# A gated attention and feed-forward kernel: lead-in in two-part waves, stacks from two queues, down matrix unscaled

## Chip, cores and metric
One core of one Trainium2 chip. The metric is device time of one execution in microseconds (us), the median of three runs.

## What is computed
x and ctx are 16 x 128 x 256 (batch, channel, position). Cut to what matters, with H = 16 groups of NH = 8 heads and fp32 throughout:

```python
def xattn(v, k, bias, c):            # v = layernorm(x), c = ctx, both as (B, H, NH, L)
    kv = v[:, :, :, None, :] * c[:, :, None, :, :]
    y = causal_conv(kv, k)           # by FFT, one filter k[h] of length L for each group h
    y = y + kv * bias
    return einsum('bhijl,bhil->bhjl', y, c)

def ffn(x):
    g = (x @ gate_w.T) * gate_s      # 256 -> 704, ternary weights
    u = (x @ up_w.T) * up_s
    return ((silu(g) * u) @ down_w.T) * down_s

x = x + tanh(g_xattn) * xattn(layernorm(x), k, bias, ctx)
out = x + tanh(g_ffn) * ffn(layernorm(x))
```

## The kernel before
A tile h is one of 16 groups: 128 rows (8 heads x 16 batches) of 256 positions. The convolution is done as attention: for each tile, TensorE multiplies v and c for all pairs of positions (scores, PSUM tile g_ps), the result is multiplied by a Toeplitz matrix of the filter (a mask, tile A), and a second product with c transposed (mix, PSUM tile out_ps) gives the sum. v and c are split into a high part that ScalarE rounds and a low part that is the rest; SP's queue copies three of these parts each into stacks v_stk and c_stk (stack_v, stack_c), so that one product has three terms on its rows. A stack has DEEP = 3 slots.

The scores of a tile come in three waves (w = 0, 1, 2) of four row groups. One wave fills g_ps, four banks of 512 columns; mask_most on VectorE (L774 to L784) masks three of them in one instruction, while take_quarter on ScalarE (L542) copies the fourth to Gs and mask_quarter on GpSimd (L381) masks that. The next wave's scores wait for both, mask_most and the copy (L957, L958).

The bias term is sum_skip on TensorE (L1006, of vbc, which GpSimd makes in skip_terms and ScalarE's times_bias prepares), skip_product on VectorE and add_skip on GpSimd. residual1 gives x1, statistics2, center2, normalize2 its norm, turn_x transposes it, and xT_high and xT_low split it for the feed-forward part. That part works on pairs of tiles: unit(pair, u) on TensorE (L1026) for six slices u of 128 hidden columns in the PSUM tile unit_ps, silu on ScalarE, times_up on VectorE, then down (L1041), residual2 and store. unit(0, u) for u >= 2 waits for times_up(0, u - 2) by h_ready.

Each engine runs a list in an order written by hand. Steps 0 to 3 (EARLY = 3) are written out one call after the other, the steps k = 4 to 19 are a loop; in step k the scores of tile k, the mix of tile k - 1, and units of a pair are done. The weights come in during steps 1 to 3: wgu is loaded by SP and split by gate_up_high (ScalarE) and gate_up_low (VectorE) in five portions; wd is loaded (L307 to L310) with its scales wd_s, which ScalarE multiplies by tanh(g_ffn); scale_down (L397) multiplies wd by them on GpSimd, six times. SP's list has the loads load_xc(h) (x and c rows of tile h), load_rest(h) (c transposed and the Toeplitz matrix) and the stacks, and each waiting entry holds all behind it. All engines' lists run strictly in order.

In the lead-in, tiles 0 to 2 are normalised by VectorE (early_normalize1, L769, one instruction), later ones by ScalarE in two (center1, normalize1), between which GpSimd gives rstd (inverse_std1, L335). ScalarE's v_high and GpSimd's v_low follow. Before the first scores TensorE does 16 products of the identity (keep_warm, L1062).

Of the kernel before, what the change touches and what calls it, by code (L numbers as in the profile page):

```python
# [6 lines left out]
B, D, L = 16, 128, 256  # L7
# [3 lines left out]
P = 128  # L11
# [23 lines left out]
EARLY = 3  # L35
LAST = H + 3
# [3 lines left out]
SCAL = 2 + 2 * NU  # L40

# [59 lines left out]
def flamingo(nc, packed, scalars, gate_up_w, down_w, down_s, out):  # L101
# [8 lines left out]
    with ExitStack() as ctx:  # L110
# [3 lines left out]
        def sem(name):  # L114
# [64 lines left out]
        wd_s_ready, wd_scaled, wd_hi_ready, wd_lo_ready = (  # L179
            sem("wd_s_ready"), sem("wd_scaled"), sem("wd_hi_ready"), sem("wd_lo_ready"))  # L180
# [10 lines left out]
            sem("g_done"), sem("most_masked"), sem("quarter_out"), sem("quarter_masked"))  # L191
        mix_done, x1_ready = sem("mix_done"), sem("x1_ready")
# [5 lines left out]
        down_done, res_ready = sem("down_done"), sem("res_ready")  # L198
# [39 lines left out]
        def _(sp):  # L238
# [16 lines left out]
            def stack_c(h):  # L255
# [13 lines left out]
            def stack_v(h):  # L269
# [54 lines left out]
        def _(pool):  # L324
# [830 lines left out]
```

## Time and profile before

| | us |
|---|---|
| median of the runs | 222.38 |
| lowest, highest | 222.08, 226.91 |
| profiled execution | 222.93 |
| its span | 221.0 |
| busy PE, VectorE, GpSimd, ScalarE | 201.1, 166.9, 163.4, 134.3 |

The span is from the first to the last instruction, and 1.93 us of the execution lie around it. PE is TensorE, DVE is VectorE, ACT ScalarE, POOL GpSimd, SPq the issues of SP's queue. A busy share is an average over a lead-in, a steady part and a tail with different limits.

### The profile page before, as it was taken

Reading aid. Unit: us, or ns where it says so; the run is one execution under the profiler, and the core shown is the slowest. Engines: PE = TensorE matmul, PEld = TensorE weight load, DVE = VectorE, ACT = ScalarE, POOL = GpSimd, SP = SyncE. Lnnn points to the kernel's source line nnn. Section 1 sums busy time; section 2 is a strip of 40 time slices with the busy share of each in tenths; the row PEclk is TensorE's granted clock in tenths of the full one; section 3 lists DMA queues with packets and bytes.
Section 4 is the critical chain, followed back from the end, with each engine's and each line's share of the span. In section 5 each row is a group of like instructions: output and inputs, shape, how many; then the busy total and the mean of one; then the engine's idle time right before and its main releaser. Section 6 shows DMA issues by size and latency. Waiting matters only on the chain.

```text
span 221.0 us, 6425 instructions
## 1 busy us (share of the span) xinstructions
PE 201.1 (91%) x2438; PEld 161.9 (73%) x2438; DVE 166.9 (76%) x307; ACT 134.3 (61%) x292; POOL 163.4 (74%) x202
## 2 busy tenths in 40 slices
PE   7556776979999999999999999999999999998994
PEld 7433443676968788696969697878878796978983
DVE  6886898899978878878788777977987778734231
ACT  3567565658665875668664967387648644454350
POOL 7786797997967799769986897789796965633240
PEclk9955899799999999999999999999999999999999
DMA  5879839153526051705262243511240101000101
GB/s 135 290 224 351 263 116 342 38 191 98 165 92 199 28 184 57 260 5 169 71 201 86 81 159 112 180 64 59 84 134 8 66 3 49 3 0 3 47 0 47
DMA packets 22213, 25.77 MB, mean 117 GB/s; under 512 B 2664, under 2 KB 18088, under 8 KB 22056
## 3 DMA queue, kind: packets, MB, share of 16 engines
q1 hardware_dynamic: 21616, 24.85, 34.3%
q10 hardware_dynamic: 568, 0.53, 0.7%
q8 instruction: 19, 0.31, 0.6%
q14 instruction: 10, 0.08, 0.1%
HBM read 10.69 MB, written 2.10 MB: 58 GB/s over the span
## 4 chain that ended last, share of the span: by engine, by line
PE 81%; DVE 13%; issue 1%; ACT 1%; DMA 1%; SPq 1%; POOL 0%; DVEq 0%; POOLq 0%
PE out_ps L989 20%; PE unit_ps L945 15%; PE unit_ps L947 13%; PE unit_ps L946 13%; PE g_ps L966 11%; DVE A L781 7%; PE out_ps L1016 4%; PE turn_ps L1002 3%; PE unit_ps L1057 2%; DVE h L822 1%; DMA v_stk<-v_sp 1%; ACT gate L583 1%; DVE wgu_lo L841 1%; DVE of_head L848 1%; SPq L280 1%
## 5 line engine op out<-in xcount | busy, mean ns | idle before, releaser
L781 DVE TENSOR_TENSOR A<-g_ps,ins 128x1536 f32<-128x1536 f32 x48 | 84.3, 1757 | 16.9 <-PE g_ps L966 16.0
L388 POOL TENSOR_TENSOR A<-Gs,ins 128x512 f32<-128x512 f32 x48 | 62.9, 1310 | 17.0 <-ACT Gs L548 16.8
L945 PE MATMUL unit_ps<-xT_hi,wgu_hi 128*128 128x256 f32 x176 | 52.1, 296 | 2.1 <-DVE wgu_lo L841 1.1
L989 PE MATMUL out_ps<-A,cT_wide 128*32 128x128 f32 (+1 forms) x1024 | 50.4, 339 | 0.0
L946 PE MATMUL unit_ps<-xT_lo,wgu_hi 128*128 128x256 f32 x176 | 49.3, 280 | 0.0
L947 PE MATMUL unit_ps<-xT_hi,wgu_lo 128*128 128x256 f32 x176 | 49.3, 280 | 0.0
L394 POOL TENSOR_TENSOR h_lo<-h,h_hi 128x256 fp32r<-128x256 f32 x42 | 30.9, 739 | 23.0 <-ACT h_hi L604 23.0
L548 ACT ACTIVATE Gs<-g_ps 128x512 f32<-128x512 f32 x48 | 28.5, 593 | 21.1 <-PE g_ps L966 20.0
L989 PEld LDWEIGHTS out_ps<-A,cT_wide 128*32 128x32 f32 x1024 | 28.8, 112 | 15.2 <-issue 4.5
L966 PE MATMUL g_ps<-c_stk,v_stk 32*128 32x128 f32 (+1 forms) x512 | 28.8, 322 | 11.8 <-DVE A L781 9.1
L966 PEld LDWEIGHTS g_ps<-c_stk,v_stk 32*128 32x128 f32 x512 | 19.6, 197 | 24.5 <-DVE A L781 11.4
L822 DVE SCALAR_TENSOR_TENSOR h<-unit_ps,scal,gate 128x256 f32<-128x256 f32 (+1 forms) x48 | 23.2, 482 | 18.6 <-ACT gate L583 18.3
L945 PEld LDWEIGHTS unit_ps<-xT_hi,wgu_hi 128*128 128x128 f32 x176 | 33.1, 188 | 4.1 <-DVE wgu_lo L841 1.3
L583 ACT ACTIVATE gate<-unit_ps,scal 128x256 f32<-128x256 f32 (+1 forms) x48 | 22.6, 472 | 19.3 <-PE unit_ps L947 18.6
L946 PEld LDWEIGHTS unit_ps<-xT_lo,wgu_hi 128*128 128x128 f32 x176 | 33.2, 188 | 0.0
L947 PEld LDWEIGHTS unit_ps<-xT_hi,wgu_lo 128*128 128x128 f32 x176 | 33.1, 188 | 0.0
L945 PE MATMUL unit_ps<-wd_hi,h_hi 128*128 128x256 f32 x84 | 24.5, 292 | 1.1 <-DVE h L822 1.1
L947 PE MATMUL unit_ps<-wd_hi,h_lo 128*128 128x256 f32 x84 | 23.7, 282 | 0.0
L946 PE MATMUL unit_ps<-wd_lo,h_hi 128*128 128x256 f32 x84 | 23.7, 282 | 0.0
L604 ACT ACTIVATE h_hi<-h 128x256 fp32r<-128x256 f32 x42 | 17.4, 413 | 9.8 <-DVE h L822 9.7
L362 POOL TENSOR_TENSOR v_sp<-v,v_sp 128x256 fp32r<-128x256 f32 x16 | 12.2, 765 | 7.7 <-ACT v_sp L511 7.7
L945 PEld LDWEIGHTS unit_ps<-wd_hi,h_hi 128*128 128x128 f32 x84 | 15.9, 189 | 2.4 <-DVE h L822 1.7
(70 smaller groups left out, 295.0 us busy)
## 6 DMA issues: line engine op xcount, KB each, us to landing
ins<-packed SPq DMA_DIRECT2D x29, 256.0 KB, 3.6
c_stk<-c_sp SPq DMA_DIRECT2D x48, 128.0 KB, 2.3
v_stk<-v_sp SPq DMA_DIRECT2D x48, 128.0 KB, 2.1
out<-res SPq DMA_DIRECT2D x16, 128.0 KB, 2.8
wgu<-gate_up SPq DMA_DIRECT2D x1, 1408.0 KB, 7.1
wd<-down SPq DMA_DIRECT2D x1, 640.0 KB, 4.8
ins<-packed ACTq DMA_DIRECT2D x2, 256.0 KB, 5.4
ins<-packed SPq DMA_DIRECT2D x2, 128.0 KB, 2.6
```

The lines of the kernel that those rows point to most:

```text
L388: nc.gpsimd.tensor_tensor(by_batch(A[:, a_slot(h, w), RG - 1, :], w), by_batch(Gs[:, w, :], w), T(h, w).unsqueeze(1).broadcast_to([P, n, B ...
L394: nc.gpsimd.tensor_tensor(h_lo[:, u, :], h_all[:, u, :], h_hi[:, u, :].bitcast(F32), ALU.subtract).then_inc(h_lo_ready, 1)
L548: nc.scalar.activation(Gs[:, w, :], g_ps[:, RG - 1, :], ACT.Copy).then_inc(quarter_out, 1)
L583: nc.scalar.activation(gate[lo:P, u % 2, :], unit_ps[0:rows, u % 2, 0:TOK], ACT.Silu, scale=scal[0:rows, GS + u:GS + u + 1]).then_inc(silu ...
L604: nc.scalar.activation(h_hi[:, u, :], h_all[:, u, :], ACT.Copy).then_inc(h_hi_ready, 1)
L781: nc.vector.tensor_tensor(by_batch(A[:, a_slot(h, w), 0:RG - 1, :].rearrange("p r n -> p (r n)"), w), by_batch(g_ps[:, 0:RG - 1, :].rearra ...
L822: nc.vector.scalar_tensor_tensor(out=h_all[lo:P, u, :], in0=unit_ps[lo:P, u % 2, at:at + TOK], scalar=scal[lo:P, US + u:US + u + 1], in1=g ...
L945: nc.tensor.matmul(dest, w_hi, a_hi, start=first, stop=False)
L946: nc.tensor.matmul(dest, w_hi, a_lo, start=False, stop=False)
L947: return nc.tensor.matmul(dest, w_lo, a_hi, start=False, stop=last)
L966: last = nc.tensor.matmul(g_ps[:, rg, n * width:(n + 1) * width], v_stk[rows, h % DEEP, bq, m], c_stk[rows, h % DEEP, bq, l], start=True, ...
L989: last = nc.tensor.matmul(out_ps[rg * QUAD:(rg + 1) * QUAD, mb * P:L], w_at, A[:, a_slot(h, w), rg, n * width:(n + 1) * width], start=((mb ...
```

## The change
1. Waves in two parts for tiles 0 to 2 (FINE = 3): scores does row groups 0 and 3 first (outer_done), then 1 and 2 (g_done). take_quarter waits for the outer part alone, mask_outer masks one bank of 512 columns and mask_inner two.
2. The last c stack and the second v stack of tile 0 are sent from ScalarE's queue. Tiles 0 to 2 are normalised by ScalarE; their c_low and tile 0's v_low go from GpSimd to VectorE.
3. The down matrix stays unscaled: scale_down is gone; scale_result on VectorE multiplies the down product by wd_s, and residual2 adds x1 in a second pass. The next units wait for res_scaled.
4. keep_warm writes a bank of unit_ps, and further calls of 6, 3, 4, 4, 3 and 4 stand in steps 0 to 2.
5. The lists of steps 0 to 3 are written anew on all engines. mix is cut at other places. gate_up_low(2) goes to GpSimd. In SP's list stack_c(4) and stack_v(4) are now ahead of the down matrix and of load(5).

```diff
+FINE = 3
+MIX = ((0, 2), (0, 3), (0, 0), (0, 1), (1, 0), (1, 1), (1, 2), (1, 3))
...
             load_rest(0)
             stack_c(0)
             stack_v(0)
+            load_rest(1)
+            load_xc(3)
             stack_c(1)
             stack_v(1)
-            load_xc(3)
             sp.dma_start(wgu[:, :, :], gate_up_w).then_inc(wgu_loaded, 16)
+            load_xc(4)
             stack_c(2)
             stack_v(2)
             load_rest(2)
             load_rest(3)
-            load(4)
             stack_c(3)
             stack_v(3)
+            load_rest(4)
+            stack_c(4)
+            stack_v(4)
             sp.wait_ge(zero_ready, 1)
...
-            def scale_down(u):
...
             def take_quarter(h, w):
-                act.wait_ge(g_done, waves(h, w))
+                act.wait_ge(outer_done if is_fine(h) else g_done, waves(h, w))
...
             c_high(0)
+            act.wait_ge(stk_zeroed[0], 2)
+            act.wait_ge(c_hi_ready, 1)
+            nc.scalar.dma_start(c_stk[STACK - 1::ROWS, 0, :, :].bitcast(F32), c_sp[:, 0, 0, :].bitcast(F32)
+                                ).then_inc(c_stacked[0], 16)
+            center1(0)
+            first_v_high()
+            act.wait_ge(v_hi_ready, 1)
+            nc.scalar.dma_start(v_stk[1::ROWS, 0, :, :].bitcast(F32), v_sp[:, 0, 0, :].bitcast(F32)
+                                ).then_inc(v_stacked[0], 16)
...
+            def scale_result(pair, s):
+                nc.vector.tensor_tensor(res[:, s, :], unit_ps[:, s, 0:L], wd_s[:, :], ALU.mult).then_inc(res_scaled, 1)
+
+            def residual2(pair, s):
+                dve.wait_ge(res_scaled, pair + s + 1)
+                nc.vector.tensor_tensor(res[:, s, :], res[:, s, :], x1[:, (pair + s) % XSLOTS, :], ALU.add
...
+                if is_fine(h):
+                    if waves(h, w) > 1:
+                        pe.wait_ge(outer_masked, waves(h, w) - 1)
+                    blocks(h, w, (0, RG - 1)).then_inc(outer_done, 1)
                 if waves(h, w) > 1:
                     pe.wait_ge(most_masked, waves(h, w) - 1)
+                blocks(h, w, (1, 2) if is_fine(h) else range(RG)).then_inc(g_done, 1)
```

SP's list in steps 2 and 3, before: the stacks of tile 3, then the down matrix and tile 5's x and c.

```order
L266 DMA c_stk<-c_sp 32x4x256 [waits c_lo_ready]
L280 DMA v_stk<-v_sp 32x4x256 [waits v_hi_ready,g_done]
L280 DMA v_stk<-v_sp 32x4x256
L280 DMA v_stk<-v_sp 32x4x256 [waits v_lo_ready]
L307 DMA wd<-down 128x5x256 [waits zero_ready]
L309 DMA wd<-down 64x256
L310 DMA wd_s<-down_s 128x256
L248 DMA ins<-packed 128x1x512
```

The same place after, where L288 is stack_v(4) (its last entry waits for v_low(4)) and L256 is load_xc(5).

```order
L260 DMA ins<-packed 128x512
L274 DMA c_stk<-c_sp 32x4x256 [waits c_hi_ready,g_done]
L274 DMA c_stk<-c_sp 32x4x256
L274 DMA c_stk<-c_sp 32x4x256 [waits c_lo_ready]
L288 DMA v_stk<-v_sp 32x4x256 [waits v_hi_ready,g_done]
L288 DMA v_stk<-v_sp 32x4x256
L288 DMA v_stk<-v_sp 32x4x256 [waits v_lo_ready]
L319 DMA wd<-down 128x5x256 [waits zero_ready]
L321 DMA wd<-down 64x256
L322 DMA wd_s<-down_s 128x256
L256 DMA ins<-packed 128x1x512
```

The six stack entries of tile 4 have moved ahead of the down matrix and of tile 5's load.

ScalarE's list in step 3, before: Gs<-g_ps are take_quarter(3,1) and (3,2), c_sp is c_high(5), gate are silu(0,0) and silu(0,1).

```order
L548 ACTIVATE Gs<-g_ps 128x512 [waits quarter_masked,g_done]
L573 ACTIVATE xT_hi<-turn_ps 128x2x128 [waits xT_done]
L494 ACTIVATE v<-ins,neg_mean 128x256 [waits v_lo_ready,moments1_ready]
L502 ACTIVATE v<-v,rstd 128x256 [waits rstd1_ready,centered1]
L511 ACTIVATE v_sp<-v 128x256 [waits v_stacked1,v_ready]
L520 ACTIVATE vb<-v,bias_all 128x256 [waits vbc_ready]
L583 ACTIVATE gate<-unit_ps,scal 128x256 [waits unit_done]
L548 ACTIVATE Gs<-g_ps 128x512 [waits quarter_masked,g_done]
L528 ACTIVATE c_sp<-ins 128x256 [waits c_stacked2,xc_loaded5]
L590 ACTIVATE wgu_hi<-wgu 128x2x384
L583 ACTIVATE gate<-unit_ps,scal 128x256 [waits unit_done]
```

And after, from take_quarter(3,1) on; the L504 row is center1(5).

```order
L567 ACTIVATE Gs<-g_ps 128x512 [waits quarter_masked,g_done]
L547 ACTIVATE c_sp<-ins 128x256 [waits c_stacked2,xc_loaded5]
L602 ACTIVATE gate<-unit_ps,scal 128x256 [waits unit_done]
L567 ACTIVATE Gs<-g_ps 128x512 [waits quarter_masked,g_done]
L602 ACTIVATE gate<-unit_ps,scal 128x256 [waits unit_done]
L609 ACTIVATE wgu_hi<-wgu 128x2x384
L707 ACTIVATE wd_s<-wd_s,tanh_g 128x256 [waits tanh_ready,wd_loaded]
L504 ACTIVATE v<-ins,neg_mean 128x256 [waits vb_ready,v_lo_ready,moments1_ready]
```

c_high(5) stood behind silu(0,0) and take_quarter(3,2) and now stands ahead of both; center1(4) to times_bias(4) have left this place for steps 2 and 3.

## Rows read from the trace of the kernel before

**Rows 1.** Windows: busy us of each engine, PEclk, DMA share, GB/s
```profile
core 0: us, PE busy (x) PEld busy (x) DVE busy (x) ACT busy (x) POOL busy (x), PEclk, DMA share, GB/s
10.00:20.00 10.00, 4.44 (x42) 3.01 (x42) 7.21 (x6) 6.61 (x11) 8.03 (x10) 0.52 0.80 272
20.00:30.00 10.00, 7.93 (x125) 4.38 (x122) 8.35 (x11) 6.20 (x14) 7.67 (x10) 0.80 0.73 229
30.00:40.00 10.00, 7.54 (x121) 4.37 (x114) 9.17 (x18) 6.23 (x15) 7.99 (x9) 0.88 0.74 246
40.00:50.00 10.00, 8.86 (x104) 7.50 (x104) 9.02 (x17) 5.74 (x13) 9.44 (x12) 0.95 0.37 120
50.00:60.00 10.00, 10.00 (x134) 7.73 (x133) 9.46 (x19) 7.90 (x17) 8.87 (x11) 1.00 0.42 133
```
**Rows 2.** Timeline of the start: start us, us, engine, line, operation
```profile
6.93 1.83 SPq L280 DMA_DIRECT2D v_stk<-v_sp  x3
...
10.91 0.80 PE L966 MATMUL g_ps<-c_stk,v_stk 32*128 32x256 f32 x8 [2.65 <-DMA v_stk<-v_sp]
...
11.76 1.76 DVE L781 TENSOR_TENSOR A<-g_ps,ins 128x1536 f32<-128x1536 f32 x1
```
**Rows 3.** Timeline: scores (2,0), (3,0), (4,0) and (4,1)
```profile
28.58 0.51 PE L966 MATMUL g_ps<-c_stk,v_stk 32*128 32x256 f32 x8 [2.07 <-DVE A L781]
...
36.41 0.50 PE L966 MATMUL g_ps<-c_stk,v_stk 32*128 32x256 f32 x8 [1.92 <-DVE A L781]
...
50.67 0.51 PE L966 MATMUL g_ps<-c_stk,v_stk 32*128 32x256 f32 x8
...
53.16 0.51 PE L966 MATMUL g_ps<-c_stk,v_stk 32*128 32x256 f32 x8
```
**Rows 4.** Costliest groups of the page (busy, mean ns, idle before), then one timeline row
```profile
L781 DVE TENSOR_TENSOR A<-g_ps,ins 128x1536 f32<-128x1536 f32 x48 | 84.3, 1757 | 16.9 <-PE g_ps L966 16.0
L388 POOL TENSOR_TENSOR A<-Gs,ins 128x512 f32<-128x512 f32 x48 | 62.9, 1310 | 17.0 <-ACT Gs L548 16.8
...
L548 ACT ACTIVATE Gs<-g_ps 128x512 f32<-128x512 f32 x48 | 28.5, 593 | 21.1 <-PE g_ps L966 20.0
...
L362 POOL TENSOR_TENSOR v_sp<-v,v_sp 128x256 fp32r<-128x256 f32 x16 | 12.2, 765 | 7.7 <-ACT v_sp L511 7.7
...
38.92 0.41 DVE L815 TENSOR_TENSOR xT_lo<-turn_ps,xT_hi 128x256 fp32r<-128x256 f32 x1
```
**Rows 5.** DMA issues at 31.6 to 32.2 us: count, KB each, us to landing
```profile
ins<-packed SPq DMA_DIRECT2D x1, 256.0 KB, 5.6
wd_s<-down_s SPq DMA_DIRECT2D x1, 128.0 KB, 5.6
```
**Rows 6.** Timeline of step 3: down matrix, load_xc(5), take_quarter(3,0), v_low(4), c_high(5), mask(3,2)
```profile
29.80 0.59 SPq L307 DMA_DIRECT2D wd<-down  x1
...
31.71 0.59 SPq L248 DMA_DIRECT2D ins<-packed  x1
...
38.09 0.58 ACT L548 ACTIVATE Gs<-g_ps 128x512 f32<-128x512 f32 x1
...
42.73 0.74 POOL L362 TENSOR_TENSOR v_sp<-v,v_sp 128x256 fp32r<-128x256 f32 x1
...
45.43 0.41 ACT L528 ACTIVATE c_sp<-ins 128x256 fp32r<-128x256 f32 x1
...
45.83 1.75 DVE L781 TENSOR_TENSOR A<-g_ps,ins 128x1536 f32<-128x1536 f32 x1
```
**Rows 7.** Timeline: a low part on VectorE beside one on GpSimd
```profile
47.89 1.11 DVE L841 TENSOR_TENSOR wgu_lo<-wgu,wgu_hi 128x512 fp32r<-128x512 f32 x1
...
48.40 1.20 POOL L355 TENSOR_TENSOR c_sp<-ins,c_sp 128x256 fp32r<-128x256 f32 x1
```
**Rows 8.** Timeline of step 5: mask(5,1), which follows the residuals
```profile
66.50 1.76 DVE L781 TENSOR_TENSOR A<-g_ps,ins 128x1536 f32<-128x1536 f32 x1 [0.87 <-PE g_ps L966]
```
**Rows 9.** Timeline of the tail
```profile
217.34 0.78 DVE L830 TENSOR_TENSOR res<-unit_ps,x 128x256 f32<-128x256 f32 x2 [2.87 <-PE unit_ps L947]
217.80 1.19 SPq L287 DMA_DIRECT2D out<-res  x2
```

More of the change, by code:

```diff
@@ L611, in _ @@
             nc.scalar.dma_start(ins[:, 2, 0:2 * L], by_group(packed[2 * P:3 * P, 0:2 * L])).then_inc(xc_loaded[2], 16)
-            nc.scalar.dma_start(ins[:, 1, 2 * L:4 * L], packed[P:2 * P, 2 * L:4 * L]).then_inc(rest_loaded[1], 16)
             c_high(0)
-            v_high(0)
-            c_high(1)
+            act.wait_ge(stk_zeroed[0], 2)
[7 more added lines that the diff above has]
+                                ).then_inc(v_stacked[0], 16)
+            c_high(1)
+            normalize1(0)
+            c_high(2)
+            center1(1)
+            normalize1(1)
+            v_high(1)
             act.wait_ge(bias_spread, 1)
@@ L649, in _ @@
             spread_cT(2)
-            gate_up_high(2)
+            center1(4)
+            normalize1(4)
+            v_high(4)
             center2(0)
@@ L664, in _ @@
             nc.scalar.activation(wd_s[:, :], wd_s[:, :], ACT.Copy, scale=tanh_g[:, 1:2]).then_inc(wd_s_ready, 1)
-            take_quarter(3, 1)
-            xT_high(1)
-            center1(4)
-            normalize1(4)
-            v_high(4)
-            times_bias(4)
-            silu(0, 0)
-            take_quarter(3, 2)
-            c_high(5)
-            gate_up_high(4)
-            silu(0, 1)
+            center1(5)
             silu(0, 2)
-            center1(5)
             normalize1(5)
@@ L967, in scores, with mix @@
                                                 c_stk[rows, h % DEEP, bq, l], start=True, stop=True)
-                last.then_inc(g_done, 1)
-            def mix(h, part):
+                return last
+            def mix(h, first, last):
                 if not is_tile(h):
                     return
-                if part == 0:
+                if first == 0:
                     pe.wait_ge(cT_ready, h + 1)
@@ L983, in mix @@
                         pe.wait_ge(x1_ready, h)
-                blocks = [(0, 2), (0, 3), (0, 0)] if part == 0 else [(0, 1)] + [(1, bq) for bq in range(BQ)]
-                for mb, bq in blocks:
+                for mb, bq in MIX[first:last]:
                     w, n, width = (bq // 2, bq % 2, L) if mb == 0 else (2, bq, P)
@@ L1071, in _ @@
                              ).then_inc(bias_spread, 1)
-            for k in range(LAST + 1):
+            keep_warm(6)
+            scores(0, 0)
+            sum_skip(0)
+            keep_warm(3)
+            scores(0, 1)
+            keep_warm(4)
+            scores(0, 2)
+            keep_warm(4)
+            scores(1, 0)
+            sum_skip(1)
+            mix(0, 0, 2)
+            scores(1, 1)
+            mix(0, 2, 8)
+            scores(1, 2)
+            keep_warm(3)
+            scores(2, 0)
+            sum_skip(2)
+            mix(1, 0, 3)
+            scores(2, 1)
+            mix(1, 3, 8)
+            scores(2, 2)
+            turn_x(0)
+            keep_warm(4)
+            scores(3, 0)
+            sum_skip(3)
+            mix(2, 0, 3)
+            turn_x(1)
+            scores(3, 1)
+            mix(2, 3, 8)
+            unit(0, 0)
+            scores(3, 2)
+            unit(0, 1)
+            unit(0, 2)
+            unit(0, 3)
+            for k in range(EARLY + 1, LAST + 1):
                 a, b, r = first_half(k), second_half(k), remainder(k)
```

238 lines of the change are left out of this document (142 added, 96 removed).

## The prediction

> **What bounds the kernel now.** I read the windows by stage first [rows 1]. From 50 us on TensorE is busy all the time at full clock; between 10 and 40 us it is busy for 4.4 to 7.9 us of each 10, and its granted clock is 0.52, 0.80 and 0.88 of 2.4 GHz. So the time can only move in three ways: the lead-in gets shorter, TensorE is made to wait somewhere behind it, or the tail behind the last product changes. VectorE, 7.2, 8.4, 9.2 and 9.0 us busy in the four windows from 10 us on, is the fullest engine of the lead-in from 30 us. Next the timeline of the start: the last pieces of the first stacks go out from 6.93 us, the first scores run at 10.91 and the first mask at 11.76 [rows 2]. Then TensorE's first scores of steps 2, 3 and 4, at 28.58, 36.41 and 50.67, and scores(4,1) at 53.16 [rows 3]. From there TensorE has no gap that this change touches until near the end, so what counts is when scores(4,1) starts in the changed kernel.
>
> **Costs.** A full mask takes 1757 ns on VectorE, a quarter 1310 on GpSimd and its copy 593 on ScalarE; 256 columns subtracted take 765 ns on GpSimd, and 0.41 us on VectorE, from PSUM [rows 4]. With 1.757 for 1536 columns and 0.41 for 256, a column costs 1.05 ns and the start 0.14 us, so a mask of 512 columns is an estimated 0.68 and one of 1024 columns 1.22 us: 1.90 for what took 1.76. That is 0.14 more per wave of VectorE, nine times, 1.3 us in all. In return TensorE's scores lie beside the other part's mask: a wave needed about 2.5 us from mask to mask (1.76 of mask, 0.51 to 0.80 of scores by the clock [rows 2, 3], 0.2 of signals), now 1.9 where nobody else is late, at best 0.6 x 9 = 5.4 us. The removed scalings of the down matrix (6 of 256 columns, so about 6 x 0.75 us of GpSimd in steps 3 and 4) free that engine. The normalisations that leave VectorE (three) are replaced there by three subtractions of 256 columns and one first low part, about equal. The keep-warm products write a bank that nobody reads and stand where TensorE would wait; I cost them at nothing (bounds 0 to +1 us, if they run at 1.2 GHz and hold the scores behind them).
>
> **The start.** SP's queue issues one DMA per 0.6 us; of the three v stacks one now goes out from ScalarE's queue. v's high part leaves ScalarE at about 6.35 instead of 6.87, its low part at 6.9 from VectorE instead of 7.66 from GpSimd, so the last stack is issued at 7.0 instead of 8.1 and its data are there 2.6 us later, at 9.6 (before: 10.8) [rows 2]. VectorE is not ready by then: two statistics, two low parts and 1.6 us of memsets put its first mask at 10.6, 1.15 us earlier than before. On DMAs from two engines the Trainium skill (DMA: Bandwidth & Descriptors, Issuing engines are not separate DMA queues) says that they interleave on the same 16 engines and that only issue time is saved. The gain above is one of issue time and of readiness alone; if transfers held the stacks instead, scores would start at 10.8 as before, and the first mask still at 11.1, 0.5 us worse than my step.
>
> **The lead-in followed.** With these durations and 0.05 to 0.15 us per signal, each wave's scores wait for the copy of the quarter before them, and this copy stands in ScalarE's queue behind center, normalize and v_high of a later tile, which wait for GpSimd's rstd, itself behind a quarter mask of 1.3 us. That ring holds waves (0,2), (1,2) and (2,1): copies at 15.0, 23.0 and 31.6. First mask of step 1 at 17.9, of step 2 at 26.3, of step 3 at 36.05 (before, for steps 2 and 3, just behind the ends of their scores, 29.1 and 36.9, and 0.3 later for VectorE's own work [rows 3]). So 2.8 us are ahead at step 2 and about 1.2 at step 3, because statistics1(4), gate_up_low(0) and xT_low(0) of VectorE now stand ahead of it: they are owed later in either kernel.
>
> **Step 3, where it turns.** Before, SP issued the down matrix at 29.80 and tile 5's x and c at 31.71, and they landed 5.6 us later, at 37.3, far ahead of the only early reader, c_high(5) on ScalarE at 45.43 [rows 5, 6]. Now stack_c(4) and stack_v(4) stand ahead of the down matrix in SP's queue, and stack_v(4) ends with a wait for v_low(4). v_low(4) follows the quarter mask (3,0) on GpSimd: copy at 37.3 on ScalarE (it waits for xn(1), whose rstd comes at 36.05; before 38.09), mask 38.0 to 39.3, v_low(4) until 39.95 (before it began at 42.73) [rows 6]. Then come 0.6 us for the stack, 3 x 0.62 for the down matrix, its rest and its scales, so load_xc(5) is issued at 42.5; with the same 0.8 MB ahead of it as before it lands at 48.1 (29.80 to 37.3 is 7.5 us from the down matrix's issue; 40.6 + 7.5).
> Meanwhile c_high(5) has moved up on ScalarE, ahead of silu(0,0) and of the copy of quarter (3,2), where it would be reached at 40.2. ScalarE would stand for 7.9 us. Queued behind it are silu(0,0), so VectorE's times_up(0,0), which stands ahead of mask(3,2), and through h_ready TensorE's unit(0,2). TensorE still does scores(3,2) and unit(0,1) until 43.8, then waits till 49.6. Then c_high(5) 48.15, silu(0,0) until 49.05, times_up(0,0) until 49.55, mask(3,2) until 51.2 (before it started at 45.83, so ended 47.6) [rows 6], times_up(0,1) until 51.6, unit(0,3) at 51.65, scores(4,0) at about 53.8 with part of the units at half clock. VectorE: statistics2(2) and statistics1(5) until 53.2, ScalarE: center1(5), silu(0,2), normalize1(5) behind GpSimd's rstd at 54.9, v_high(5), silu(0,3), and the copy of (4,0) until 57.05. scores(4,1) starts at 57.1 instead of 53.16: **+3.9 us**. A bound below: if ScalarE is released at 45.5 (v_low(4) at 38.5, and 7.0 for the transfers) scores(4,1) starts at about 54.0, +0.9. A bound above: v_low(4) at 41.5 (GpSimd and VectorE slow each other, as where a low part took 1.20 on GpSimd beside one of 1.11 on VectorE [rows 7]; two of these pairs lie in steps 2 and 3) gives +5.5.
>
> **The tail and the rest.** The scaling by wd_s moves to two VectorE passes per pair. In the odd steps they lie ahead of mask(k,1), before which VectorE stood 0.87 us idle for its scores, and are hidden there [rows 8]. Behind the last product nothing hides them: the two residuals took 0.78 us from 217.34 and the last store left at once [rows 9]; two more passes of the same kind are **+0.75 us** (0.4 to 0.9). Without the scalings nothing else gets earlier, since TensorE has no gap there.
>
> **Sum.** The profiled execution took 222.93 us, 1.93 around its span of 221.0. 222.93 + 3.9 + 0.75 = 227.6; the median of the runs, 222.38, lies 0.55 below it, so 227.1 us.
>
> **Rivals.**
> Covered stall: transfers land faster than before, or GpSimd gets to v_low(4) sooner, and ScalarE stands only until 45.5. For it: the lead-in is ahead by 1 to 3 us in places. Against: 0.8 MB lie ahead of the load, and the wait for v_low(4) cannot come before the scores of (3,0) at 36. With +0.9 and +0.75: 222.93 + 1.65 - 0.55 = 224.0.
> No stall at all (not slower): c_high(5) is reached no earlier than its data, for instance since I misplace one of the two queues. Then step 3 runs as planned, unit(0,3) from 45.65, scores(4,0) at 47.05, scores(4,1) held by the copy of (4,0) until about 51.3, -1.9, and the tail +0.75: 221.2. It decides if the load lands before about 41 us.
> The whole lead-in pays (faster): waves run at VectorE's pace alone, without ScalarE's and GpSimd's ring, and no stall. I count some 3.7 us of VectorE's idle time in my schedule between 12 and 40 us, so 221.2 - 3.7 = 217.5. For it: masks and scores overlap. Against: every copy waits its turn in the queues.
> The clock falls in the stall: TensorE idle for 5.8 us. Before, it went to 0.52 in the window of 10 to 20 us, where TensorE was busy 4.4 of 10 [rows 1]. Units, scores and mix up to scores(4,1) cost about 5.5 us at full clock from unit(0,2) on, and up to 2.4 more than I took are lost if the low clock lasts: 229.5. The Trainium skill (TensorE: Matmul & The Clock Gate, Part 1) says that idle time throttles the array to 1.2 GHz; by this rule the 5.8 us would bring just this case, where I have it for a part of the units only.
>
> **How the numbers follow.** Forecast 0.50 (225.5 to 228.5), covered stall 0.20, no stall 0.10, all paid 0.08, low clock 0.12. About 2% (4.4 us, 226.8 and 217.9) is what a measurement of this kernel can tell from no change. Slower by over 2%: 0.35 of the forecast's 0.50 and the low clock, 0.47; faster 0.07; the rest, 0.46, within. Leaving out the all-paid case, most of half of the no-stall case, and a little above: 221.2 to 229.3.
>
> **What would show it.** Right: ScalarE idle for 5 to 8 us before c_high(5), released by a DMA into ins; the down matrix issued at 40 to 42 us; TensorE idle between unit(0,1) and unit(0,2); mask(3,0) at 35 to 37; scores(4,1) near 57; about 1.5 us of VectorE behind the last product. Wrong: xc(5) landed before 42 us, or scores(4,1) before 53 us.

## The result and the profile after

| | before | after |
|---|---|---|
| median of the runs, us | 223.75 (222.08 to 226.91, 4 runs) | 232.80 (231.71 to 234.50, 4 runs) |
| ratio, 95% interval | | 1.043 (1.037 to 1.049) |
| profiled execution, its span | 222.93, 221.0 | 232.43, 230.5 |

The change makes the kernel 4.3% slower. I had forecast 227.1 us, with a range up to 229.3: the sign is right, the size is not, and the time lies outside the range. Executions of one and the same kernel with the new lead-in differ by 4 to 5 us (e5_psum_load5, its mean granted clock between 0.999 and 0.976: 221.06 to 225.67), so the ratios leave disturbed runs out, and medians of four runs can differ for this reason alone.

The windows of the changed kernel, with the columns of [rows 1], show the lead-in first.

```profile
core 0: us, PE busy (x) PEld busy (x) DVE busy (x) ACT busy (x) POOL busy (x), PEclk, DMA share, GB/s
10.00:20.00 10.00, 8.37 (x94) 5.92 (x92) 9.09 (x16) 7.39 (x14) 9.02 (x11) 1.00 0.90 303
20.00:30.00 10.00, 8.02 (x150) 5.64 (x152) 8.85 (x19) 7.70 (x16) 8.39 (x11) 1.00 0.66 220
30.00:40.00 10.00, 7.40 (x125) 5.01 (x116) 9.55 (x15) 6.45 (x15) 8.22 (x9) 1.00 0.19 64
40.00:50.00 10.00, 6.00 (x52) 5.62 (x51) 5.46 (x9) 2.76 (x6) 4.29 (x4) 0.89 0.84 282
50.00:60.00 10.00, 9.85 (x132) 7.71 (x132) 8.19 (x17) 6.77 (x15) 8.02 (x10) 0.94 0.39 130
```

TensorE's clock is full from 10 to 40 us, where it had been 0.52, 0.80 and 0.88. In return the engines stand still for 4 to 7 us of the window from 40 to 50 us. The timeline of step 3 shows on what.

```profile
35.39 1.76 DVE L838 TENSOR_TENSOR A<-g_ps,ins 128x1536 f32<-128x1536 f32 x1 [0.38 <-PE g_ps L1050]
...
38.18 1.19 POOL L379 TENSOR_TENSOR v_sp<-v,v_sp 128x256 fp32r<-128x256 f32 x1
...
39.97 0.59 SPq L319 DMA_DIRECT2D wd<-down  x1
...
41.88 0.59 SPq L256 DMA_DIRECT2D ins<-packed  x1
...
46.04 0.42 ACT L547 ACTIVATE c_sp<-ins 128x256 fp32r<-128x256 f32 x1 [7.18 <-DMA ins<-packed]
46.36 0.46 ACT L602 ACTIVATE gate<-unit_ps,scal 128x256 f32<-128x256 f32 x1
...
46.85 0.48 DVE L879 SCALAR_TENSOR_TENSOR h<-unit_ps,scal,gate 128x256 f32<-128x256 f32 x1 [4.44 <-ACT gate L602]
...
47.25 1.75 DVE L838 TENSOR_TENSOR A<-g_ps,ins 128x1536 f32<-128x1536 f32 x1
...
52.01 0.51 PE L1050 MATMUL g_ps<-c_stk,v_stk 32*128 32x256 f32 x8
...
54.73 0.51 PE L1050 MATMUL g_ps<-c_stk,v_stk 32*128 32x256 f32 x8 [0.15 <-ACT Gs L567]
```

v_low(4) ends at 39.37 and sets the down matrix free, load_xc(5) goes out at 41.88, and c_high(5) stands for 7.18 us until it has landed. silu(0,0), times_up(0,0) and mask(3,2) follow in turn. Yet scores(4,1) is at 54.73 against 53.16 [rows 3]: 1.57 us late, not 3.9.

The larger part is behind this. The same instruction of every step, sum_skip(k), dates a step; here for k = 5 and 15, first before, then after.

```profile
67.83 0.70 PE L1016 MATMUL out_ps<-vbc,same_b 128*128 128x256 f32 x2
...
186.17 0.70 PE L1016 MATMUL out_ps<-vbc,same_b 128*128 128x256 f32 x2
```

```profile
69.39 0.70 PE L1099 MATMUL out_ps<-vbc,same_b 128*128 128x256 f32 x2
...
194.64 0.70 PE L1099 MATMUL out_ps<-vbc,same_b 128*128 128x256 f32 x2
```

Ten steps that took 118.34 us take 125.25. With the lead-in's 1.56 and the end's 1.1 (35.9 us from sum_skip(15) on, before 34.8) that is, to within 0.1 for the rounded spans, the 9.5 us of span: **1.56 + 6.91 + 1.1**. Step 7 of the changed kernel shows the place: VectorE and GpSimd, then TensorE's scores(7,2), then VectorE at the same place before (L830 are the two residuals).

```profile
91.21 0.75 DVE L889 TENSOR_TENSOR res<-unit_ps,wd_s 128x256 f32<-128x256 f32 x2
...
91.45 1.28 POOL L405 TENSOR_TENSOR A<-Gs,ins 128x512 f32<-128x512 f32 x1 [0.86 <-ACT Gs L567]
...
91.87 2.02 DVE L893 TENSOR_TENSOR res<-res,x 128x256 f32<-128x256 f32 x2
...
92.68 0.93 POOL L369 TENSOR_TENSOR c_sp<-ins,c_sp 128x256 fp32r<-128x256 f32 x1
...
93.82 1.74 DVE L838 TENSOR_TENSOR A<-g_ps,ins 128x1536 f32<-128x1536 f32 x1
...
95.71 0.67 PE L1050 MATMUL g_ps<-c_stk,v_stk 32*128 32x128 f32 x16 [1.00 <-DVE A L838]
```

```profile
89.16 0.75 DVE L830 TENSOR_TENSOR res<-unit_ps,x 128x256 f32<-128x256 f32 x2
...
90.64 1.76 DVE L781 TENSOR_TENSOR A<-g_ps,ins 128x1536 f32<-128x1536 f32 x1 [0.73 <-PE g_ps L966]
```

The two scaling passes read PSUM and take 0.75 us. The two additions read res and x1, both in SBUF, lie beside GpSimd's quarter mask and low part, and take 2.02 us. mask(7,1) starts 2.61 us after the first pass instead of 1.48, and scores(7,2) has TensorE stand 1.00 us for it, where it had not waited. Over the whole kernel, one instruction of the two lines takes (min/median/max in ns, then the first and last start in us):

```profile
L893 DVE TENSOR_TENSOR res<-res,x x16: 413/956/1384, 67.1 to 227.2; 128x256 f32<-128x256 f32 x16
```

```profile
L889 DVE TENSOR_TENSOR res<-unit_ps,wd_s x16: 412/415/425, 66.5 to 226.6; 128x256 f32<-128x256 f32 x16
```

At the end, where GpSimd rests, the same additions take 0.41 us each; behind the last product stand four passes instead of two [rows 9].

```profile
226.21 0.78 DVE L889 TENSOR_TENSOR res<-unit_ps,wd_s 128x256 f32<-128x256 f32 x2 [2.87 <-PE unit_ps L1023]
...
226.91 0.75 DVE L893 TENSOR_TENSOR res<-res,x 128x256 f32<-128x256 f32 x2
227.35 1.19 SPq L295 DMA_DIRECT2D out<-res  x2
```

### The profile page after: what moved, and what is told of

It reads as the page before. It is cut to its first block, busy times and chain, and to the rows that moved or that the text cites. A ratio compares the mean times of both kernels' runs of the same rounds, so it can differ in the third digit from the quotient of the medians.

```text
span 230.5 us, 6553 instructions
## 1 busy us (share of the span) xinstructions
PE 207.1 (90%) x2486; PEld 169.8 (74%) x2486; DVE 177.3 (77%) x332; ACT 136.1 (59%) x298; POOL 159.1 (69%) x193
## 4 chain that ended last, share of the span: by engine, by line
PE 69%; POOL 10%; issue 5%; DVE 5%; ACT 4%; DMA 3%; SPq 1%; ACTq 0%; DVEq 0%; POOLq 0%
PE out_ps L1072 16%; PE unit_ps L1021 14%; PE unit_ps L1023 12%; PE unit_ps L1022 12%; PE g_ps L1050 7%; POOL A L405 6%; PE out_ps L1099 3%; DMA ins<-packed 3%; PE unit_ps L1141 2%; PE turn_ps L1085 2%; DVE A L838 2%; POOL rstd L353 1%; POOL v_sp L379 1%; ACT Gs L567 1%; ACT gate L602 1%
## 5 line engine op out<-in xcount | busy, mean ns | idle before, releaser
L838 DVE TENSOR_TENSOR A<-g_ps,ins 128x1536 f32<-128x1536 f32 x39 | 68.4, 1755 | 9.3 <-PE g_ps L1050 8.3
L1021 PE MATMUL unit_ps<-xT_hi,wgu_hi 128*128 128x256 f32 x176 | 53.4, 304 | 5.3 <-DVE h L879 4.0
L1023 PE MATMUL unit_ps<-xT_hi,wgu_lo 128*128 128x256 f32 x176 | 50.9, 289 | 0.0
L1022 PE MATMUL unit_ps<-xT_lo,wgu_hi 128*128 128x256 f32 x176 | 50.7, 288 | 0.0
L1072 PE MATMUL out_ps<-A,cT_wide 128*32 128x128 f32 (+1 forms) x1024 | 48.1, 329 | 0.4 <-issue 0.4
L1021 PEld LDWEIGHTS unit_ps<-xT_hi,wgu_hi 128*128 128x128 f32 x176 | 34.7, 197 | 7.2 <-issue 4.4
L1022 PEld LDWEIGHTS unit_ps<-xT_lo,wgu_hi 128*128 128x128 f32 x176 | 34.7, 197 | 0.0
L1023 PEld LDWEIGHTS unit_ps<-xT_hi,wgu_lo 128*128 128x128 f32 x176 | 34.5, 196 | 0.0
L379 POOL TENSOR_TENSOR v_sp<-v,v_sp 128x256 fp32r<-128x256 f32 x15 | 11.4, 762 | 6.4 <-ACT v_sp L523 6.4
```

The costliest lines, as they stand in the source:

```text
L838: nc.vector.tensor_tensor(by_batch(A[:, a_slot(h, w), 0:RG - 1, :].rearrange("p r n -> p (r n)"), w), by_batch(g_ps[:, 0:RG - 1, :].rearra ...
L1021: nc.tensor.matmul(dest, w_hi, a_hi, start=first, stop=False)
L1022: nc.tensor.matmul(dest, w_hi, a_lo, start=False, stop=False)
L1023: return nc.tensor.matmul(dest, w_lo, a_hi, start=False, stop=last)
L1072: done = nc.tensor.matmul(out_ps[rg * QUAD:(rg + 1) * QUAD, mb * P:L], w_at, A[:, a_slot(h, w), rg, n * width:(n + 1) * width], start=((mb ...
```

## The experiments

Every kernel is told by the same four numbers of its profiled execution: when sum_skip(5) starts (the lead-in), the ten steps to sum_skip(15), what is left to the end, and the span. The kernel before was run again beside each group (medians 224.53 us for e1 to e4, 223.04 for e5 to e8, 222.50 for e9 to e12), so across groups the ratios count and not the medians.

| kernel | sum_skip(5) | to (15) | to the end | span | median of runs | ratio to before (95%) |
|---|---|---|---|---|---|---|
| before | 67.83 | 118.34 | 34.8 | 221.0 | | |
| after | 69.39 | 125.25 | 35.9 | 230.5 | 232.80 | 1.043 (1.037 to 1.049) |
| e1_no_scale | 70.36 | 118.35 | 34.9 | 223.6 | 225.37 | 1.009 (1.004 to 1.014) |
| e2_scale_in_psum | 70.18 | 118.33 | 36.0 | 224.5 | 226.83 | 1.012 (1.004 to 1.019) |
| e3_add_late | 70.99 | 120.70 | 35.5 | 227.2 | 229.01 | 1.022 (1.014 to 1.030) |
| e4_load5_early | 69.58 | 126.52 | 35.9 | 232.0 | 231.21 | none given |
| e5_psum_load5 | 66.50 | 118.29 | 36.0 | 220.8 | 222.46 | 0.992 (0.988 to 0.996) |
| e6_no_warm | 68.74 | 118.33 | 36.0 | 223.1 | 225.74 | 1.014 (1.004 to 1.025) |
| e7_full_waves | 67.47 | 118.34 | 36.0 | 221.8 | 223.71 | 0.997 (0.992 to 1.002) |
| e8_before_two_passes | 69.31 | 123.72 | 35.9 | 228.9 | 229.98 | 1.028 (1.020 to 1.037) |
| e9_scale_by_gpsimd | 69.41 | 118.31 | 34.8 | 222.5 | 220.48 | 0.990 (0.987 to 0.993) |
| e10_c5_behind | 69.45 | 118.30 | 36.0 | 223.7 | 223.84 | 0.997 (0.992 to 1.002) |
| e11_one_queue | 66.24 | 118.29 | 36.0 | 220.5 | 225.81 | 1.006 (0.999 to 1.013) |
| e12_quarter_early | 69.51 | 118.30 | 34.8 | 222.6 | 224.34 | 0.991 (0.986 to 0.995) |

### e1_no_scale: the changed kernel without the scaling
It leaves out the factor down_s tanh(g_ffn).

```diff
-                        scale_result(r, 0)
-                        scale_result(r, 1)
                         residual2(r, 0)
...
-                nc.vector.tensor_tensor(res[:, s, :], res[:, s, :], x1[:, (pair + s) % XSLOTS, :], ALU.add
+                nc.vector.tensor_tensor(res[:, s, :], unit_ps[:, s, 0:L], x1[:, (pair + s) % XSLOTS, :], ALU.add
```

> Leaves the scaling of the down product by down_s times tanh(g_ffn) out; residual2 is one pass from PSUM again, as in the kernel before. All of the new lead-in stays. Theory A (the two VectorE passes per pair cost most of the loss, because mask(k,1) gets late in the odd steps): scores(k,2) no longer waits from step 7 on, the time falls from 232.4 to 223.5 to 225.5 us; what stays is the 1.6 us by which scores(4,1) is late. Theory B (the loss comes from the lead-in, whose lateness leaves stacks or loads late in the steady part): the waits of scores(k,2) stay, 230 us or more.

225.37 us. The ten steps are back at 118.35, the end at 34.9. So all that is lost behind the lead-in comes with the two passes. What is left, 2.5 us at sum_skip(5), belongs to the lead-in with its stall (c_high(5) stood 7.79 us).

### e2_scale_in_psum: the same two passes, no instruction with both inputs in SBUF

```diff
-                nc.vector.tensor_tensor(res[:, s, :], unit_ps[:, s, 0:L], wd_s[:, :], ALU.mult).then_inc(res_scaled, 1)
+                nc.vector.tensor_tensor(unit_ps[:, s, 0:L], unit_ps[:, s, 0:L], wd_s[:, :], ALU.mult
+                                        ).then_inc(res_scaled, 1)
...
-                nc.vector.tensor_tensor(res[:, s, :], res[:, s, :], x1[:, (pair + s) % XSLOTS, :], ALU.add
+                nc.vector.tensor_tensor(res[:, s, :], unit_ps[:, s, 0:L], x1[:, (pair + s) % XSLOTS, :], ALU.add
```

> Two passes as in the changed kernel, but the first writes back to the down product's PSUM bank and the second reads that bank and x1, so neither reads two SBUF tensors; the next pair's units wait for the second pass. Theory A1 (a pass with two SBUF inputs waits for GpSimd's quarter mask: 0.96 us in the median and up to 1.38 instead of 0.41): each pass takes 0.42 us, the four of a pair 1.6 us, mask(k,1) is late by 0.1 at most, and the time is 224.5 to 226 us. Theory A2 (the number of passes counts, whatever their operands): the second passes stay near 1 us or mask(k,1) stays late by 1.2 us, 231 us or more.

226.83 us. The timeline of VectorE in its step 7:

```profile
91.52 0.76 DVE L887 TENSOR_TENSOR unit_ps<-unit_ps,wd_s 128x256 f32<-128x256 f32 x2
92.18 0.74 DVE L894 TENSOR_TENSOR res<-unit_ps,x 128x256 f32<-128x256 f32 x2
93.00 1.76 DVE L838 TENSOR_TENSOR A<-g_ps,ins 128x1536 f32<-128x1536 f32 x1
```

Four passes of 0.41 us each end where TensorE's scores end, and the ten steps take 118.33. As many passes, at the same place, beside the same work of GpSimd. What differs is the PSUM bank: the product is written back to it, the addition reads it, so no pass has both inputs in SBUF, and the next units wait for the second pass instead of the first. The count of passes is thus hidden as I had said, and their length beside GpSimd is not.

### e3_add_late: the additions behind mask(k,1)

```diff
-                        residual2(r, 0)
-                        residual2(r, 1)
                     mask_most(k, 1)
                     xT_low(k - 2)
+                    if r is not None:
+                        residual2(r, 0)
                     residual1(k - 1)
...
+                    if r is not None:
+                        residual2(r, 1)
```

> The changed kernel with the two adds of residual2 moved behind mask(k,1) (one ahead of residual1, one behind skip_product). Theory A: mask(k,1) follows two passes of 0.4 us and is on time, so scores(k,2) does not wait; the adds stay slow (0.9 to 1.4 us each beside GpSimd), but lie where VectorE has room: 224.5 to 227 us. If VectorE's total work is what binds (it is 86% busy in the steady part), the delay only moves to mask(k,2) and the units behind it: 229 us or more.

229.01 us, 2 us above theory A's range and just where the other one began. mask(7,1) is on time (0.73 us idle before it, as before), and the additions are short for the most part (494 ns on average), but the first one, 0.93 us at 96.48, puts mask(7,2) back to 97.94. The ten steps lose 2.4 us: behind mask(k,1) VectorE has no room to spare for them.

### e4_load5_early: tile 5's load ahead of the stacks of tile 4

```diff
             stack_v(3)
+            load(5)
             load_rest(4)
             stack_c(4)
             stack_v(4)
...
-            load(5)
```

> The changed kernel with tile 5's loads issued ahead of the rest of tile 4 and its stacks in SP's list, so they no longer stand behind the wait for v_low(4). Theory C (ScalarE's 7.2 us at c_high(5) cost the lead-in its gain): this idle time goes, mask(3,2) starts at 43 to 44.5 instead of 47.25, scores(4,1) at 50.5 to 52 instead of 54.7, and the time falls by 2.5 to 4 us, to 228.5 to 230. Rival D (the ring of ScalarE and GpSimd in step 4 takes over): scores(4,1) stays above 53.5 and the time falls by under 1.2 us.

231.21 us, with runs from 226.75 to 233.89. In the profiled execution ScalarE no longer stands at c_high(5) (43.60), but TensorE's clock was half for parts of 26 to 43 us, and scores(4,1) came at 54.92, as late as in the changed kernel (54.73). That is rival D's sign, in an execution whose mean clock was 0.962 against 0.981 there; so by itself this run settles nothing, and e5_psum_load5 repeats it.

### e5_psum_load5: e2 and e4 together

> Both repairs: the result is scaled inside its PSUM bank (as in e2_scale_in_psum, 226.8 us) and SP sends the load of tile 5 ahead of the rest and the stacks of tile 4 (as in e4_load5_early). Theory C (the 1.6 us by which scores(4,1) is late in the changed kernel come from ScalarE standing 7 us at c_high(5)): no such stall, scores(4,1) at about 53.2 and about 225.3 us. Theory D (scores(4,1) is held as long by what VectorE and the clock owe in the lead-in, stall or not): no stall, but scores(4,1) at 54.5 to 55 and 226.5 to 228 us.

222.46 us, ratio 0.992 where e2_scale_in_psum had 1.012: 2.0%, or 4.4 us, less, and 0.8% faster than before. c_high(5) and scores(4,0) and (4,1) in its timeline:

```profile
40.75 0.41 ACT L547 ACTIVATE c_sp<-ins 128x256 fp32r<-128x256 f32 x1
...
48.25 0.51 PE L1051 MATMUL g_ps<-c_stk,v_stk 32*128 32x256 f32 x8
...
51.84 0.39 PE L1051 MATMUL g_ps<-c_stk,v_stk 32*128 32x256 f32 x4 [1.02 <-ACT Gs L567]
```

scores(4,1) is 1.32 us ahead of before, sum_skip(5) 1.33 ahead and 3.7 ahead of e2_scale_in_psum, both at a mean granted clock of 0.982. Neither theory had this size: C gave the removal 1.5 us, D none. The stall, with what it does to the clock, cost 3.7 us; at sum_skip(5) less of it was seen, since the rest of the new lead-in is 1.3 us ahead of the old one.

### e6_no_warm: e5 without the added unread products

```diff
-            keep_warm(6)
...
-            keep_warm(3)
```

(and so for all six added calls)

> e5_psum_load5 without the six added calls of unread products in steps 0 to 2 (the first 16 stay). Theory D1 (these products hold the granted clock up): the granted clock from 15 to 40 us falls below that of e5_psum_load5 and scores(4,1) comes 1 to 3 us later, so 227 to 230 us. Theory D2 (the clock there follows the real products and the unread ones only stand in gaps): within 0.5 us of e5_psum_load5.

225.74 us, 3.3 more. Windows of TensorE from 10 us, first e5_psum_load5, then this kernel:

```profile
10.00:20.00 10.00, 8.98 (x78) 0.83 0.89 307
20.00:30.00 10.00, 8.08 (x146) 1.00 0.64 206
30.00:40.00 10.00, 7.40 (x98) 0.83 0.41 131
```

```profile
10.00:20.00 10.00, 6.57 (x44) 0.51 0.87 304
20.00:30.00 10.00, 7.89 (x110) 0.81 0.66 209
30.00:40.00 10.00, 6.22 (x100) 0.88 0.40 126
```

Without them the granted clock falls to 0.51 and 0.81, as it was before the change [rows 1], and sum_skip(5) and scores(4,1) come 2.24 us later. Theory D1 in its mechanism; its 227 to 230 us were 1.3 us or more too many.

### e7_full_waves: e5 with undivided waves (FINE = 0)

```diff
-            mask_outer(0, 0)
-            mask_inner(0, 0)
+            mask_most(0, 0)
```

> e5_psum_load5 with the waves of tiles 0 to 2 undivided (one scores group, one mask of three banks, the quarter copied after all four). If the division is what the new lead-in lives on, as my prediction counts it (0.6 us per wave, nine waves, less what the ring with ScalarE and GpSimd eats), the first mask of step 3 moves from about 35.4 to 38 or more and the time goes up by 2 to 4 us. Rival: the ring holds the waves anyway and the division costs 0.14 us of VectorE per wave: no later than e5_psum_load5, or up to 1 us earlier.

223.71 us. The expected 2 to 4 us were too many: the first mask of step 3 starts at 36.88, where e5_psum_load5 has 36.07 and 38 or more was expected, sum_skip(5) is 0.97 us later, the medians are 1.25 us apart, and the intervals of the ratios overlap. Executions with like granted clocks say more: at 0.982 to 0.983 this kernel took 223.60 to 223.76 us and e5_psum_load5 222.44 and 222.67, at 0.997 to 0.999 it took 221.29 and 221.49 and e5_psum_load5 221.06 to 221.44. The division is worth about 1 us at the first clock and next to nothing at the second, where the rival is right that other waits hold the waves; it is never the several that 0.6 us per wave would give.

### e8_before_two_passes: the kernel before with part 3 alone

```diff
-            scale_down(0)
...
-                nc.vector.tensor_tensor(res[:, s, :], unit_ps[:, s, 0:L], x1[:, (pair + s) % XSLOTS, :], ALU.add
+                nc.vector.tensor_tensor(res[:, s, :], unit_ps[:, s, 0:L], wd_s[:, :], ALU.mult).then_inc(res_scaled, 1)
...
+                nc.vector.tensor_tensor(res[:, s, :], res[:, s, :], x1[:, (pair + s) % XSLOTS, :], ALU.add
```

> The kernel before with part 3 of the change alone: down matrix unscaled, two more passes of VectorE per pair, the second with both inputs in SBUF. Theory A (this pass meets GpSimd's quarter mask and takes 0.95 to 1.4 us instead of 0.41, so each odd step from 5 on is 0.5 to 2 us late): the lead-in as before or up to 1 us earlier, a pair of steps takes 24.2 to 25 us instead of 23.55, and about 229 to 231 us in all. Rival (the lateness needs the new lead-in, which leaves VectorE less ahead): the passes lie in idle time and only the tail grows, 224.5 to 225.5 us.

229.98 us, theory A. The ten steps lose 5.4 us and the end 1.0. Its additions are as slow as in the changed kernel:

```profile
L825 DVE TENSOR_TENSOR res<-res,x x16: 411/956/1383, 67.0 to 225.6; 128x256 f32<-128x256 f32 x16
```

So part 3 needs nothing of the rest of the change to cost 6.4 us of span. In this execution sum_skip(5) is not earlier without the scalings but 1.5 us later, with a clock of 0.50 from 29 to 32 us, where the kernel before had 1.00. Where both kernels were granted 0.969 or 0.970 in the mean, their spans are 226.6 and 226.8 against 220.2 to 220.9 us before, some 6 us more: what the ten steps and the end account for. So there the lead-in can't be much later; that this execution's 1.5 us come from the clock is likely and not shown.

### e9_scale_by_gpsimd: e5 with part 3 undone
SP's list has the down matrix ahead of tile 5's load again, and wd_s and the rstd of tile 5 are made earlier.

```diff
-            load(5)
-            load_rest(4)
-            stack_c(4)
-            stack_v(4)
             sp.wait_ge(zero_ready, 1)
...
+            load(5)
+            load_rest(4)
+            stack_c(4)
+            stack_v(4)
...
             skip_terms(4)
+            scale_down(0)
+            scale_down(1)
             mask_quarter(3, 2)
```

> The new lead-in with part 3 undone: GpSimd scales the down matrix in steps 3 and 4 again, the residual is one pass, and SP sends the down matrix and then the load of tile 5 ahead of the stacks of tile 4. Against e5_psum_load5 (222.46 us, ratio 0.992) the two extra passes behind the last product and the two of pair 14 go, which is 1.15 us by its trace. Theory: lead-in 1.3 us ahead of before as in e5_psum_load5, tail as before, about 221.3 us (ratio 0.987). Rival: the six scalings of 0.74 us stand in GpSimd's way in steps 3 and 4 (tile 4's and 5's v_low and rstd) and the lead-in loses what the tail gains: 222.5 to 223.5 us.

220.48 us, ratio 0.990: the fastest of all. The median is 2.0 us below that of e5_psum_load5, where 1.15 was expected, but the ratios overlap (0.992), and where both were granted 0.997 or more it is 220.32 to 220.68 against 221.06 to 221.44: 0.8 to 0.9 us. The rest of the 2.0 is only how many executions of each had a low clock. Its end takes 34.8 as before. Its profiled execution (224.33) is one with a low clock in the lead-in (mean 0.977), so its 69.41 can't be set against 66.50.

### e10_c5_behind: late load, but c_high(5) further back (e2)

```diff
             take_quarter(3, 1)
-            c_high(5)
             silu(0, 0)
             take_quarter(3, 2)
             silu(0, 1)
+            c_high(5)
```

> e2_scale_in_psum (tile 5 still loaded late) with c_high(5) moved on ScalarE behind silu(0,0), the copy of quarter (3,2) and silu(0,1). Theory S (what cost 3.7 us between e2_scale_in_psum and e5_psum_load5 is only what stood behind c_high(5) on ScalarE): mask(3,2) at 44 to 45 us, and 222.5 to 223.5 us. Rival L (the late load holds statistics1(5) and center1(5) anyway, so that v of tile 5, silu(0,3) and the copy of quarter (4,0) come late): mask(3,2) early, but scores(4,1) at 53.5 or later, and 224.5 to 226 us.

223.84 us, with a lowest run of 221.56 (e5_psum_load5: 221.06). Windows of TensorE of e9_scale_by_gpsimd, where tile 5 comes early, and of this kernel, where it comes late; the two profiled executions have nearly the same clocks:

```profile
20.00:30.00 10.00, 8.26 (x119) 0.83 0.59 192
30.00:40.00 10.00, 7.20 (x96) 0.83 0.69 227
```

```profile
20.00:30.00 10.00, 8.20 (x116) 0.83 0.66 216
30.00:40.00 10.00, 7.01 (x96) 0.81 0.21 71
```

sum_skip(5) is at 69.41 and 69.45. The expected signs don't decide by themselves: the median lies between the two ranges, mask(3,2) came at 47.15 and not at 44 to 45, and scores(4,1) at 54.79 as rival L had it. But e9_scale_by_gpsimd, with the early load and the same clock, has 47.12 and 54.75. Against e5_psum_load5, which loads early and has c_high(5) where it was, executions with like granted clocks took 221.56 us at 0.995 (there 221.06 to 221.44 at 0.997 and more), 222.46 at 0.982 (222.44 and 222.67) and 225.21 and 225.62 at 0.975 and 0.977 (225.03 to 225.67). So theory S: the late load costs half a microsecond at most by itself; what cost was the place of one instruction on ScalarE, ahead of silu(0,0).

### e11_one_queue: e5 with all first stacks sent by SP

```diff
-                        if V_PART[s] == part and (h, s) != (0, 1):
+                        if V_PART[s] == part:
```

> e5_psum_load5 with all six pieces of tile 0's stacks sent by SP. The first scores come about 0.6 us later (one more issue on SP ahead of the last piece, 10.2 to 10.4 us instead of 9.7), and the first mask follows them at about 10.8 to 11.0, since VectorE is not free before 10.6 anyway. If the start counts as my prediction has it, 0 to 0.3 us in all: 222.4 to 222.8 us. Rival: the start shifts the clock's rise or the ring of the first waves, and 0.6 to 1.5 us are lost.

In its profiled execution (222.40 us) the first scores are at 10.02 where e5_psum_load5 has 9.47, the first mask at 10.75 (10.90), and sum_skip(5) at 66.24 (66.50): nothing is lost. The median is 225.81, since three of four runs took 225.7 to 226.2. Whether the one queue makes such runs more frequent, four runs don't tell: inconclusive.

### e12_quarter_early: e9 with the copy of (4,0) further forward

```diff
             silu(0, 2)
+            take_quarter(4, 0)
             normalize1(5)
             v_high(5)
```

> e9_scale_by_gpsimd with the copy of quarter (4,0) ahead of normalize1(5), v_high(5) and silu(0,3) on ScalarE, since scores(4,1) stood 1.02 us for this copy in e5_psum_load5. Theory: the copy runs at about 49 instead of 51.2 us, scores(4,1) is then held by mask(4,0) and starts 0.5 us earlier: 220.8 us. Rival: silu(0,3) is as much later and holds unit(0,5): same as e9_scale_by_gpsimd.

The copy runs at 51.82, and scores(4,1) starts 3.24 us behind scores(4,0) instead of 3.60. But sum_skip(5) comes 18.06 us behind sum_skip(4) instead of 17.82. The lowest run is 220.58 (e9_scale_by_gpsimd: 220.32), the ratios are 0.991 and 0.990. No gain: what the copy gives is lost again before sum_skip(5), as the rival forecast, but not by silu(0,3) and unit(0,5). VectorE's gate_up_low(4), a difference of two SBUF tensors ahead of mask(4,1), first in e9_scale_by_gpsimd, then here:

```profile
54.64 0.95 DVE L912 TENSOR_TENSOR wgu_lo<-wgu,wgu_hi 128x768 fp32r<-128x768 f32 x1
```

```profile
54.52 2.07 DVE L914 TENSOR_TENSOR wgu_lo<-wgu,wgu_hi 128x768 fp32r<-128x768 f32 x1
```

There it started 0.13 us ahead of GpSimd's quarter mask (54.77), kept its time, and the quarter mask took 1.97 us. Here the earlier copy lets the quarter mask go first (54.49, 1.28 us), and the difference takes 2.07. mask(4,1) starts at 56.51 instead of 55.51, and scores(4,2) at 58.40 as there. It is the pairing of the additions once more.

## Why the prediction was right or wrong

**The failed step** stands in the paragraph on the tail: the two extra passes "lie ahead of mask(k,1), before which VectorE stood 0.87 us idle for its scores, and are hidden there". I took 0.75 us for the pair, from the residuals, which read PSUM. The additions read SBUF twice and take 2.0 to 2.3 us a pair in steps 7 to 13 (1.55 in step 5). From step 5 on, each two steps take 0.5, 1.1, 1.3, 2.7 and 1.3 us more than before. The 2.7 is in step 11, where TensorE's granted clock fell to 0.50 at 147 to 149 us after TensorE had stood for 1.25 of the 4 us from 143 on; without it, as in e8_before_two_passes, ten steps lose 5.4 us. Measured for this term: +6.91 us over ten steps, against 0. With it falls the premise that TensorE has no gap behind scores(4,1) that this change touches: scores(k,2) waits in the odd steps. e1, e2 and e8 show the cause from three sides: no passes, passes on PSUM, passes without the new lead-in. I had the warning in my own rows: a low part on VectorE took 1.11 us beside one of GpSimd's [rows 7], and I used it for step 3 only. The Trainium skill (SBUF — State Buffer, Who interferes with whom) says that a VectorE instruction with two SBUF inputs contends with a GpSimd instruction that reads SBUF, and one with at most one doesn't, outside two-port modes that an addition of two tensors doesn't have. These runs agree: 956 ns in the median against 415, and 414 in e2_scale_in_psum. By it the price should have come from that pairing, not from the residuals.

**The start** held: first scores at 9.70 (I said 9.6), first mask at 10.79 (10.6). In e11_one_queue, without the second queue, the first scores came 0.55 us later and the first mask no later.

**The lead-in** by hand: first masks of steps 1, 2 and 3 at 17.26, 25.60 and 35.39, where I had 17.9, 26.3 and 36.05. Within 0.7 us.

**The stall** is as described, and over-sized. v_low(4) ended at 39.37 (39.95), load_xc(5) left at 41.88 (42.5), and it landed 4.1 us later at 46.0, not at 48.1; mask(3,2) started at 47.25 instead of 49.55. These 2.3 us are the whole difference between +3.9 and the +1.57 measured. The mis-sized term is mostly the transfer: I took 7.5 us from the issue of the down matrix to the landing, and it was 6.1; the other 0.6 us are v_low(4), which came earlier than I had it. The result lies nearer to the covered-stall rival (+0.9) than to the forecast, inside the forecast's own bounds. TensorE idled 4.0 us (5.8). Against the same lead-in without it, the stall cost 3.7 us.

**The low clock** came as well, as in my last rival: behind the stall the granted clock was 0.71 and 0.50, in these windows of TensorE.

```profile
47.00:49.00 2.00, 1.52 (x8) 0.71 1.04 391
49.00:51.00 2.00, 2.00 (x12) 0.50 0.26 88
51.00:53.00 2.00, 2.00 (x18) 0.94 0.04 12
```

It is part of the +1.57. The Trainium skill (TensorE: Matmul & The Clock Gate, Part 1) has idle time throttle the array to 1.2 GHz; the trace agrees, the 0.50 here is that level, and it came behind 4.0 us of idle time.

**The keep-warm products** I priced at nothing, and looked only for what they might cost. They give 2.2 us at sum_skip(5) and 3.3 us between the medians (e6_no_warm).

**The rival "no stall"** (scores(4,1) 1.9 us ahead, 221.2 us in all) is what e5_psum_load5 makes real: 1.3 ahead, 222.46 us. No run came near the 217.5 us of "the whole lead-in pays": in e5_psum_load5 too scores(4,1) stood 1.02 us for a copy.

**The tail** was +0.75 by my count. Measured +1.1: 0.68 behind the last product (the stores leave 1.14 us after the first pass starts, before 0.46), and 0.40 at the residuals of pair 12: the four passes hold xT_low(15) behind them on VectorE, and the units of the last pair wait for it (31.57 us from sum_skip(15) to the last scaling, 31.17 before for the last residuals). I had not counted that pair.

Sum: 3.9 + 0 + 0.75 forecast, 1.56 + 6.91 + 1.1 measured. Two errors of opposite sign hid one another in part. That the sign came out is in part luck: with the stall and the tail but without the slow additions, as in e2_scale_in_psum, the kernel is 1.2% slower (0.4 to 1.9%), and most of the measured 4.3% comes from the term that I had at nothing.

## What to carry to other kernels

Price an added instruction by its operands and by what runs beside it, not by its size: two SBUF inputs beside a busy GpSimd doubled it here, and writing the product back to PSUM cured it. When a load moves behind a wait in one queue, look at where its first reader stands in another queue, and what is queued behind that reader: moving this one instruction back was worth as much as loading early, to within half a microsecond. Compare executions with like granted clocks before you price a difference of 1 us. Of several ways to undo a bad part, try its removal first: with the scaling back on GpSimd the new lead-in gives its best, 1% under the kernel before.

## What was not expected of the hardware

- The same addition of 256 columns took 413 ns with GpSimd at rest, 956 in the median beside it and 1384 at most; GpSimd's low part beside it took 0.93 us instead of 0.74.
- Of a VectorE instruction with two SBUF inputs and a GpSimd mask, the one that started first kept its time: 0.95 us beside 1.97 in e9_scale_by_gpsimd, 2.07 beside 1.28 in e12_quarter_early.
- Products that nobody reads, a few per gap, held the granted clock of 10 to 20 us at 0.83 where it was 0.51 without them.
- With the new lead-in the clock is lower in some executions than in others of the same kernel: sum_skip(5) at 66.24 and 66.50 in two kernels (mean clock 0.992 and 0.982), at 69.41 to 69.58 in four that differ little from them (0.977 and, in e4_load5_early, 0.962), and 220.3 to 224.3 us for one and the same kernel.
